# Graph attention with top-p cut: norm of x in eight pieces, moments before the logits, last pair by tile, final norm from early loads

**Profile.** How to read it: one execution, slowest core, us unless ns; L and a number is a source line. 1 busy time by engine, 2 the same in 40 slices (tenths; PEclk the granted TensorE clock), 3 DMA queues, 4 the chain that set the end, 5 groups by cost and what they waited for, 6 DMA issues and landing times.

```text
span 2093.1 us, 27167 instructions
## 1 busy us (share of the span) xinstructions
PE 1674.2 (80%) x8358; PEld 1260.7 (60%) x8476; DVE 1850.1 (88%) x4393; ACT 1420.7 (68%) x1619; POOL 1295.5 (62%) x2395
## 2 busy tenths in 40 slices
PE   2649999959999999999554958945999599999991
PEld 1317777747777777777322746733776477777770
DVE  4869999999999999995648999999999999999967
ACT  2657777748888888883647847844887488887821
POOL 0266566526666666661248867888788888888812
PEclk9869999979999999999966989977999799999995
DMA  4005555525555555555101212211222232222232
GB/s 131 1 1 169 166 172 176 177 93 175 174 175 176 176 176 177 171 169 174 50 1 35 90 46 86 86 52 35 86 86 86 74 94 86 86 86 87 86 109 62
DMA packets 172895, 227.11 MB, mean 109 GB/s; under 512 B 6544, under 2 KB 163664, under 8 KB 168592
## 3 DMA queue, kind: packets, MB, share of 16 engines
q1 hardware_dynamic: 168080, 157.75, 24.4%
q10 hardware_dynamic: 4608, 67.11, 8.8%
HBM read 214.48 MB, written 10.35 MB: 107 GB/s over the span
## 4 chain that ended last, share of the span: by engine, by line
DVE 54%; POOL 20%; issue 10%; PE 8%; ACT 4%; DMA 2%; DVEq 0%; SPq 0%; POOLq 0%; ACTq 0%
DVE small L1023 10%; DVE below L1018 9%; DVE bufs L1153 7%; DVE bufs L981 7%; POOL g L810 3%; DVE small L1037 3%; DVE window L1035 3%; POOL g L812 2%; PE ps_logits L404 2%; PE ps_turn L417 2%; PE ps_adj L441 2%; POOL top_of L856 2%; PE ps_att L428 1%; DVE probs_t L949 1%; DVE below L1105 1%
## 5 line engine op out<-in xcount | busy, mean ns | idle before, releaser
L599 ACT ACTIVATE probs_t<-ps_turn 128x512 f32<-128x512 f32 x512 | 287.8, 596 | 321.7 <-PE ps_turn L417 305.5
L417 PE MATMUL ps_turn<-eye_sb,bufs 128*128 128x128 f32 x2048 | 320.4, 298 | 213.5 <-DVE bufs L1153 165.3
L428 PE MATMUL ps_att<-probs_t,xa 128*128 128x256 f32 x2048 | 452.2, 379 | 2.7 <-ACT probs_t L599 2.7
L428 PEld LDWEIGHTS ps_att<-probs_t,xa 128*128 128x128 f32 x2048 | 388.8, 190 | 61.5 <-ACT probs_t L599 3.7
L417 PEld LDWEIGHTS ps_turn<-eye_sb,bufs 128*128 128x128 f32 x2048 | 231.8, 148 | 308.0 <-DVE bufs L1153 184.2
L1023 DVE MAX8 small<-below 128x8 f32<-128x256 f32 x1056 | 351.5, 411 | 2.2
L1018 DVE SCALAR_TENSOR_TENSOR below<-bufs,top_of 128x4096 f32<-128x4096 f32 x66 | 296.3, 4490 | 44.4 <-POOLq L857 30.3
L981 DVE TENSOR_SCALAR_CACHE_REDUCE bufs<-ps_logits 128x1024 f32<-128x1024 f32 x256 | 302.4, 1212 | 21.4 <-PE ps_logits L404 20.7
L1153 DVE SCALAR_TENSOR_TENSOR bufs<-bufs,tests 128x4096 f32<-128x4096 f32 x64 | 286.7, 4480 | 6.0 <-DVE bad_any L1009 6.0
L567 ACT ACTIVATE bufs<-bufs,neg_max 128x2048 f32<-128x2048 f32 x128 | 254.6, 1993 | 33.7 <-DVE neg_max L987 33.7
L810 POOL TENSOR_SCALAR g<-raw,g,point 128x1 f32<-128x1 f32 x64 | 121.7, 1902 | 201.6 <-ACT point L582 190.2
(11 more groups left out here) (247 smaller groups left out, 2609.2 us busy)
## 6 DMA issues: line engine op xcount, KB each, us to landing
adj_buf<-adj_t SPq DMA_DIRECT2D x256, 512.0 KB, 4.7
xf<-adj ACTq DMA_DIRECT2D x32, 2048.0 KB, 8.0
z_sum<-z_pair SPq DMA_DIRECT2D x31, 128.0 KB, 1.9
xa_next<-fin SPq DMA_DIRECT2D x16, 128.0 KB, 2.2
xf_next<-fin SPq DMA_DIRECT2D x16, 128.0 KB, 2.0
fin<-z_sum SPq DMA_DIRECT2D x16, 128.0 KB, 2.3
out<-xf SPq DMA_DIRECT2D x1, 1920.0 KB, 8.3
u_eye<-u_t SPq DMA_DIRECT2D x2, 64.0 KB, 2.1
```

The costliest lines, as they stand in the source:

```text
L417: mm = pe.transpose(ps_turn[:, f % 2, j * P:(j + 1) * P], bufs[:, buf, blk * P:(blk + 1) * P], eye_sb[:])
L428: mm = pe.matmul(ps_att[:, 0:2 * P], xa[:, j, :], probs_t[:, j, :], start=(j == 0), stop=(j == NT - 1))
L599: act.activation(probs_t[:, 4 * f:4 * f + 4, par * P:(par + 1) * P], ps_turn[:, f % 2, :].rearrange("p (j i) -> p j i", i=P), ACT.Copy).th ...
```

**Timings so far.**

- median of 3 runs: 2093.89 us (2093.73 to 2094.11)
- profiled execution: 2094.93 us, span 2093.1 us
- busy: PE, DVE, ACT, POOL: 80%, 88%, 68%, 62% of the span
- granted TensorE clock, mean: 0.921 of full speed
- DMA, mean: 109 GB/s, 227.11 MB
- chain that ended last: DVE 54%, POOL 20%, issue 10%, PE 8%, ACT 4%, DMA 2%

**Reference program.**

```python
def top_p_attention(X, W1, W2, W3):
    q, k = X @ W1.T @ W2.T, X @ W3.T
    probs = softmax(q @ k.T)
    # keep the largest until their sum reaches TOP_P = 0.9
    A = probs * mask
    return A / maximum(A.sum(-1), 1e-12)

h = maximum(layernorm(x), 0.0)
R = adj + eye; R = R / R.sum(-1)
Z = 0; Xf = Xa = h
for n in range(2):
    A = top_p_attention(Xa, W1, W2, W3)
    Xf = R @ Xf
    Xa = A @ Xa
    Z = Z + Xf @ U1[n].T + Xa @ U2[n].T
out = x + layernorm(h + Z) * ln_g + ln_b
```

**Change tried.**

- **Load and norm of x.** x is laid out per partition by the host and comes in eight DMAs; the norm runs group by group of four tiles, its passes placed between those of the splits of earlier groups. The weights are loaded by ACT's queue.
- **Splits.** The first bf16 part is written by ACT straight into q_ac and k_ca and the second into q_ab, k_ab and k_ba, upper or lower half as wanted; DVE writes the third part in place on 64 partitions, and GpSimd copies two first parts.
- **Moments.** Their products run in front of the logits of tile 0, and ACT copies them before the first exponential.
- **Last pair.** The product of its tiles is made tile by tile, that of tile 31 between the transposes of tile 31; the adjacency product of the pair is placed around tile 30. This is done in both steps.
- **Final norm.** x plus the shift is made in step 0 and kept in DRAM, and comes back during step 1 into q's and k's space, as does the gain. z of tiles 0 to 27 is reloaded once pair 13 is stored, behind the base load of pair 15 in the queue; z of the last four tiles stays in SBUF. DVE, not ACT, squares.
- **Layouts.** The DRAM tensors of xa, xf and z and the transposed adjacency are laid out so that what a partition reads lies together.

```diff
-    xa_dram = nc.dram_tensor("xa_next", [N, D], F32, kind="Internal").ap()
-    xf_dram = nc.dram_tensor("xf_next", [N, D], F32, kind="Internal").ap()
-    z_dram = nc.dram_tensor("z_sum", [N, D], F32, kind="Internal").ap()
+    xa_dram = nc.dram_tensor("xa_next", [P, NT, D], F32, kind="Internal").ap()
+    xf_dram = nc.dram_tensor("xf_next", [P, NT, D], F32, kind="Internal").ap()
+    xs_dram = nc.dram_tensor("x_shifted", [P, NT, D], F32, kind="Internal").ap()
+    z_dram = nc.dram_tensor("z_sum", [P, NT, D], F32, kind="Internal").ap()
...
+        EARLY = NT - BUFS
+        z_early = bufs[:, 0, 0:EARLY * D].rearrange("p (t d) -> p t d", d=D)
+        z_last = bufs[:, 2, 0:BUFS * D].rearrange("p (t d) -> p t d", d=D)
+        x_shifted = bufs[:, 3, :].rearrange("p (t d) -> p t d", d=D)
+        x_out = qk[:, 1:3, :].rearrange("p a n -> p (a n)").bitcast(F32).rearrange("p (t d) -> p t d", d=D)
         adj_rows = xf[:].rearrange("p t d -> p (t d)")
         squares = bufs[:, 1, :].rearrange("p (t d) -> p t d", d=D)
         gain = q_ab[:, 0:2 * D].bitcast(F32)
-        shift = q_ab[:, 2 * D:4 * D].bitcast(F32)
+        shift = z_pair[:, 0, :]
...
+        G = BANK // P
+        lo, hi = slice(0, DA), slice(DA, 2 * DA)
+        first = (q_ac, k_ca)
...
-        norm_parts = ((z_most, MOST, slice(0, MOST)), (z_pair[:], NT - MOST, slice(MOST, NT)))
+        norm_parts = ((z_early, EARLY, slice(0, EARLY)), (z_last[:], BUFS, slice(EARLY, NT)))
...
-            sp.dma_start(xa[:], tiled(x)).then_inc(loaded_x, 16)
-            sp.dma_start(eye_sb[:], eye).then_inc(loaded_w, 16)
-            sp.dma_start(w1_sb, w1).then_inc(loaded_w, 16)
-            sp.dma_start(w2t_sb, w2_t).then_inc(loaded_w, 16)
-            for half in range(2):
-                sp.dma_start(wk2[:, half, :], w3_t).then_inc(loaded_w, 16)
+            for g in range(NB):
+                sp.dma_start(xa[:, bass.ts(g, G), :], x[:, bass.ts(g, G), :]).then_inc(loaded_x[g], 16)
             for b, u_t in enumerate((u2_t, u1_t)):
-                sp.dma_start(u_eye[:, b, 0:D], u_t[0]).then_inc(loaded_w, 16)
-                sp.dma_start(u_eye[:, b, D:2 * D], eye).then_inc(loaded_w, 16)
-                sp.dma_start(u_last[:, b, :], u_t[1]).then_inc(loaded_w, 16)
+                sp.dma_start(u_eye[:, b, 0:D], u_t[0]).then_inc(loaded_u, 16)
+                sp.dma_start(u_eye[:, b, D:2 * D], eye).then_inc(loaded_u, 16)
+                sp.dma_start(u_last[:, b, :], u_t[1]).then_inc(loaded_u, 16)
+            sp.dma_start(shift, ln_b.unsqueeze(0).to_broadcast([P, D])).then_inc(loaded_ln, 16)
...
-                    src = adj_t[c * JC * P:(c + 1) * JC * P, bass.ts(p, 2 * P)].rearrange("(j q) i -> q j i", q=P)
+                    src = adj_t[p, :, bass.ts(c, JC), :]
...
+            def final_loads():
+                sp.wait_ge(x_saved, 16)
+                sp.wait_ge(logits_ready, STEPS * NT * NC)
+                sp.dma_start(x_out, xs_dram).then_inc(x_out_loaded, 16)
+                sp.dma_start(gain, ln_g.unsqueeze(0).to_broadcast([P, D])).then_inc(gain_loaded, 16)
+
             for step in range(STEPS):
                 if step == 0:
                     load_adj(0, 0, range(AB))
+                    sp.dma_start(x_shifted, x).then_inc(x_reloaded, 16)
+                    sp.wait_ge(x_moved, 1)
+                    sp.dma_start(xs_dram, x_shifted).then_inc(x_saved, 16)
                 for p in range(PAIRS):
                     load_adj(step, p, range(AB, AC))
                     if p < PAIRS - 1:
                         load_adj(step, p + 1, range(AB))
-                    if p > 0:
+                    if p > 0 and (step == 0 or p < PAIRS - 1):
                         store(step, p - 1)
                     if step == 1:
                         load_base(p)
+                    if step == 1 and p == PAIRS - 2:
+                        final_loads()
...
-            sp.wait_ge(adj_done, STEPS * PAIRS)
-            sp.dma_start(xf[:], tiled(x)).then_inc(final_loaded, 16)
-            sp.wait_ge(logits_ready, STEPS * NT * NC)
-            sp.dma_start(gain, ln_g.unsqueeze(0).to_broadcast([P, D])).then_inc(final_loaded, 16)
-            sp.dma_start(shift, ln_b.unsqueeze(0).to_broadcast([P, D])).then_inc(final_loaded, 16)
...
             sp.wait_ge(turn_full, fill_of_turn(1, NT - BUFS) + NB)
-            sp.wait_ge(stored, stored_before(1, PAIRS - 1))
-            sp.dma_start(z_most, tiled(z_dram)[:, 0:MOST, :]).then_inc(final_loaded, 16)
-            for half, tiles in enumerate((slice(0, MOST), slice(MOST, NT))):
+            sp.wait_ge(stored, stored_before(1, PAIRS - 2))
+            sp.dma_start(z_early, z_dram[:, 0:EARLY, :]).then_inc(z_early_loaded, 16)
+            for half, (_, _, tiles) in enumerate(norm_parts):
...
+                    if step == 0:
+                        pe.wait_ge(normed, g + 1)
...
+                    pe.wait_ge(placed, n + 1)
...
-            def turn(step, t):
+            def att_of_fill(step, t, f):
+
+                half = slice(t % 2 * P, t % 2 * P + P)
+                pe.wait_ge(turn_free, fill_of_turn(step, t) + f + 1)
+                for j in range(G * f, G * f + G):
+                    mm = pe.matmul(ps_att[:, half], xa[:, j, :], probs_t[:, j, half], start=(j == 0), stop=(j == NT - 1))
+                return mm
+
+            def turn(step, t, behind=lambda f: None):
 
                 base = fill_of_turn(step, t)
                 buf = t % BUFS
                 pe.wait_ge(masked, NT * step + t + 1)
                 for f in range(NB):
+                    if f >= 2:
+                        behind(f - 2)
...
-                pe.wait_ge(qk_split, NB * (step + 1))
-                pe.wait_ge(k_ca_placed, NB * (step + 1))
-                pe.wait_ge(k_ba_placed, NB * (step + 1))
-                logits_of(step, 0)
                 moments_of(step)
-                logits_of(step, 1)
+                pe.wait_ge(part2_ready, 3 * NB * (step + 1))
+                pe.wait_ge(part3_ready, 2 * NB * (step + 1))
+                for t in range(2):
+                    logits_of(step, t)
...
-                for t in range(NT + 1):
+                for t in range(NT - 1):
...
+                adj_product(step, PAIRS - 1, range(0, 2))
+                turn(step, NT - 2)
+                adj_product(step, PAIRS - 1, range(2, 4))
+                finish(step, PAIRS - 2)
+                adj_product(step, PAIRS - 1, range(4, AC))
+                pe.wait_ge(att_copied, PAIRS * (step + 1) - 1)
+                for f in range(NB):
+                    att_of_fill(step, NT - 2, f)
+                turn(step, NT - 1, lambda f: att_of_fill(step, NT - 1, f))
+                att_of_fill(step, NT - 1, NB - 2)
+                att_of_fill(step, NT - 1, NB - 1).then_inc(att_done, 1)
                 finish(step, PAIRS - 1)
...
-            load_rows(0)
-            act.wait_ge(squared, 1)
-            act.activation(bufs[:, 0, :], xa[:].rearrange("p t d -> p (t d)"), ACT.Square).then_inc(squared, 1)
-            act.wait_ge(squared, 3)
-            act.activation(stat[:, 3, :], stat[:, 2, :], ACT.Sqrt).then_inc(squared, 1)
-            act.wait_ge(wq_ready, 1)
-            act.activation(wq2[:].rearrange("p a b -> p (a b)"), ps_att[:, 0:2 * DA], ACT.Copy).then_inc(w_ready, 1)
+            act.dma_start(eye_sb[:], eye).then_inc(loaded_w, 16)
+            act.dma_start(w1_sb, w1).then_inc(loaded_w, 16)
+            act.dma_start(w2t_sb, w2_t).then_inc(loaded_w, 16)
+            for half in range(2):
+                act.dma_start(wk2[:, half, :], w3_t).then_inc(loaded_w, 16)
+
+            def square_x(g):
+                act.wait_ge(centred, g + 1)
+                act.activation(bufs[:, 0, bass.ts(g, BANK)], xa[:, bass.ts(g, G), :].rearrange("p t d -> p (t d)"),
+                               ACT.Square).then_inc(squared, 1)
+
+            def root_x(g):
+                act.wait_ge(var_ready, g + 1)
+                act.activation(stat[:, 3, bass.ts(g, G)], stat[:, 2, bass.ts(g, G)], ACT.Sqrt).then_inc(rooted, 1)
 
             def build_qk(step):
 
-                first, end = NB * step, NB * (step + 1)
-                lo, hi = slice(0, DA), slice(DA, 2 * DA)
-                take_x(first)
-                for n in range(first, end):
+                start, end = NB * step, NB * (step + 1)
+                if step == 0:
+                    square_x(0)
+                    square_x(1)
+                    root_x(0)
+                    square_x(2)
+                    root_x(1)
+                    act.wait_ge(wq_ready, 1)
+                    act.activation(wq2[:].rearrange("p a b -> p (a b)"), ps_att[:, 0:2 * DA], ACT.Copy).then_inc(w_ready, 1)
+                take_x(start)
+                if step == 0:
+                    square_x(3)
+                    root_x(2)
+                    load_rows(0)
+                for n in range(start, end):
+                    g, i = n - start, n % 2
```

(209 more changed lines are left out.)

48 lines of the change are left out of this document (26 added, 22 removed).

**Predicted.** DVE, busy 88% of the span, was taken as the bound, its search loop unchanged; savings at start, moments, turn, step 1 build and tail, 30 + 7 + 8 + 7 + 5 + 27 = 84 us, took 2094 to 2010 us, range 1996 to 2028.

**Outcome.** Run time went down by 3.1%.

The kernel after the change took 2028.18 us, median of 4 runs (2027.94 to 2032.95), against 2094.0 us (2093.73 to 2095.32) for the kernel before: ratio 0.9691, 95% interval 0.9678 to 0.9704. That is 65.8 us less. The forecast was 84 us less, and the time lies 0.2 us above the top of its range. The profiled execution has a span of 2026.5 us, 66.6 less than before. One of the four runs, the one of 2032.95 us, had a mean granted TensorE clock of 0.926 where the others had 0.931.

What follows compares the result with a forecast made beforehand.

Steps and rivals of the forecast that it cites:

- Start, up to the copy of the Gram matrix: Step 0 load, norm and build: norm in eight pieces hides among the splits, Gram copy near 59 instead of 88.6, 30 us.
- Moments ahead of the first logits: Gram copy to first search: moment products end about 8 us after the copy instead of 16; 7 us, and 8 in step 1.
- Between the steps: Turn of the steps: last pair's product by tile, half done before the last mask, 6 us, plus 1 for the contiguous reload.
- Build of step 1: Build of q and k in step 1: shorter because ACT's copies drop, 5 us.
- Tail: After the last mask: earlier z load lets DVE start near 2027 (19 us), shift moved away (8 us); 27 us in all.
- That the main loop would keep its time: DVE's search loop in both steps, about 25 us a tile: left alone by the change, 0 us gained.
- The one way in which the kernel was to become slower: Transposed adjacency late for PE in the loop: extra 3 us on each of 32 tile pairs, about 2106 us; slower 0.01.

**Why the direction was right and the size was not.**

**Main cause of the outcome.** The kernel became 65.8 us faster because waits and passes were taken out at the start, between the two steps and at the end, while the search loop stayed as it was. The largest part is the tail: 69.0 us from the last mask to the end became 38.1, as DVE no longer waits 21.8 us for z and one of its multiplies takes 3.9 us instead of 12.3. It was not 84 us because the norm of x in pieces, as ordered, does not hide beside the build. With the norm's DVE passes moved ahead of the split's in each group, and nothing else changed, the kernel took 2011.3 us, against 2028.2.

**Start, up to the copy of the Gram matrix that ends the build of q and k: forecast 30 us, measured 7.8. This is the step that failed.** The forecast let the transposes start near 12 us, and they did (12.4). It then put a group of 512 nodes at 5.5 to 6 us, as if DVE's work (3 us of norm and 2.5 of split) ran beside PE's. It added up durations and did not follow the order. DVE normed a coming group only after it had waited for the split of an earlier one, which waited for PE's product, and PE made that product only after it had transposed a normed group. So PE's 4.8 us and DVE's turn stood one after the other, and a group took 10.1 us. Moving the passes ahead made it 6.8 us and brought the Gram copy to 61.4 us, 27.2 us before that of the kernel before: so 19.4 of the 22.2 us that were missing came from the order. The mended build still had groups of 6.8 us where 5.5 to 6 had been put. Norming x whole, ahead of everything, gave 2014.2 us: 14.0 faster than the pieces, since a group then took 3.7 us. The gain that the start did show came from the new splits and the earlier x: with x normed whole the build took 35.4 us where the kernel before took 47.1, and it began 8.1 us earlier. A DVE pass over a piece also took 0.6 to 0.7 us and not an eighth of 4.43, 0.55. The end at 2028.2 hides part of this miss: the other stretches gave 4.8 us more than forecast together, and so 22.2 us too little at the start became 17.4 in the profile.

**Moments ahead of the first logits: forecast 7 us in step 0 and 8 in step 1, measured 8.1 and 6.3.** Right. With the moments put back behind the first logits the kernel took 2050.5 us, 22.3 more, of which 16.9 belong to the order by the profile; some 3 of them are DVE's addition of the shift, which then falls on GpSimd's guess chain.

**Between the steps: forecast 7 us (6 for the last pair's product by tile, 1 for the reload), measured 8.0.** Right: with that pair's product whole the stretch from the last mask to the first transposes took 33.2 us instead of 27.0, and the reload took 7.47 us instead of 9.21. That kernel took 2036.2 and 2036.4 us in two runs and 2044.8 and 2045.5 in two.

**Build of step 1: forecast 5 us, measured 8.9.** The mechanism was right and the term too small: without a norm in the loop a group takes 3.7 us, where the kernel before took 4.9.

**Tail: forecast 27 us, measured 30.9.** The forecast had DVE wait some 3 us for z still; it did not wait. The last store also took 3.3 us to land instead of 5.2. With the final loads issued late again DVE waited 9.3 us and the kernel took 2037.1; the other 12.5 of the 21.8 us were not tested alone. The slow multiply of the kernel before was read rightly as the doing of GpSimd's addition of the shift, which held DVE until it ended. With that addition put back at the end the kernel took 2038.9 us, though there it was DVE's wait of 9.6 us that cost the time and not a slow multiply.

**That the main loop would keep its time** held within 2.0 us in step 0 and 1.4 in step 1; both were lost, and where they went stays open. The one way in which the kernel was to become slower, a transposed adjacency that comes late with the new layouts, did not come about: among PE's longest waits in the loop, in either step, there is no DMA.

**What to carry to other kernels.**

When work is cut in pieces to hide it in a pipeline, write down for one group the order of instructions on each engine and follow one round of it, instead of adding busy times: a queue that puts the next group's preparation behind a wait for the last group's result turns two engines into one. Here the order alone was worth 16.9 us (2011.3 against 2028.2), and whole passes ahead of the loop beat badly ordered pieces by 14.0 (2014.2). In a tail, issue each load as soon as its source is final, and keep long GpSimd passes off the stretch in which DVE does the last work.

**What the runs showed of the hardware that was not expected.**

**A DVE instruction with two inputs in SBUF and a GpSimd instruction exclude each other for their whole length.** GpSimd's addition of 128x256 took 0.72 us while DVE was idle and 4.45 us when it began beside a DVE multiply of 3.88; a GpSimd instruction on 128x1 took 4.61 beside an addition of 4.42. A GpSimd pass of 128x4096 took 8.80 us alone and 12.68 when it began 0.13 us after a DVE multiply of 4.15, and the next DVE multiply of that shape took 12.27 instead of 4.15. The recorded durations hold the time spent waiting, on both engines. A DVE instruction with one input in SBUF did not hold GpSimd: in the kernel before the same addition took its 0.72 us inside a DVE reduction.

```profile
2058.38 4.15 DVE L1193 TENSOR_REDUCE stat<-bufs 128x30 f32<-128x3840 f32 x1 [3.47 <-ACT bufs L637]
...
2061.49 0.72 POOL L711 TENSOR_TENSOR z_pair<-fin 128x256 f32<-128x256 f32 x1 [34.97 <-ACT fin L629]
```

This agrees with the Trainium skill, page "SBUF — State Buffer", section "SBUF: two separate sides", which says that the port pair the two engines share is an exclusive lock and not a split of bandwidth, that a DVE instruction with two SBUF inputs competes for it with a GpSimd instruction that reads SBUF, and that whichever starts first has it for the whole instruction while the other is blocked.

**The granted clock of TensorE differs between runs in the turn-taking build.** PE was busy about half the time there. From 22 to 32 us the changed kernel's profile shows a granted clock of 0.83; two of the edited kernels, with the same instructions there, show 0.66. The windows view (window, its length, busy time of PE, PEld, DVE, ACT and POOL, granted clock, DMA share, GB/s) of the changed kernel and of the one with the pair's product whole:

```profile
22.00:32.00 10.00, 4.77 (x16) 3.34 (x16) 5.74 (x13) 4.17 (x10) 1.29 (x2) 0.83 0.45 192
```

```profile
22.00:32.00 10.00, 6.01 (x16) 3.62 (x16) 4.58 (x11) 2.97 (x7) 1.29 (x2) 0.66 0.49 208
```

Four product matmuls took 3.20 us there instead of 1.97, a group 11.3 instead of 10.1, and the first mask came 5.0 us later. The granted level is a mean between 1.0 (2.4 GHz) and 0.5 (1.2 GHz). The changed kernel's own runs differ in the same way, by 5 us: 2027.9 to 2028.3 at a mean clock of 0.931, and 2032.95 at 0.926. What decides between the two courses was not tried. For a reading it means that differences of 5 us between such kernels are taken from marks behind the build, not from the end alone.
